# One block for both stages, and a last slot whose FFN chunks are accumulated tile by tile

## The chip, the cores and the metric

The kernel runs on one core of a Trainium2 chip. The metric is the time of one execution on the device, in microseconds. TensorE (PE in the rows) multiplies, VectorE (DVE), ScalarE (ACT) and GpSimd (POOL) do elementwise work, and SyncE (SP) issues every transfer between DRAM and the core's memory.

## What is computed

```python
xn = layernorm(x)                                  # x: 8 x 1024 x 512
local  = softmax(q k^T * scale) v                  # one head of 128, full attention
sparse = softmax(top-102-of-1024 of the scores) v  # another head, own q, k, v
mem    = [xp, softmax(xp bank^T) bank] @ mem_out_w + mem_out_b      # xp = xn @ memory_proj_w
pred   = gelu((xn @ pred_in + b) @ pred1 + b) @ pred2 + b
s = concat(local, sparse, mem, pred) @ warboss_w + warboss_b
g = silu(relu(xn @ w1 + b1) @ w2 + b2)             # FFN of width 2048
out = x + s * g
```

## The kernel before

Every product is done in a split form to keep float32 accuracy: `product` (lines 65 to 69) issues three matmuls, high by high, high by low and low by high. "Splitting" a value means that ScalarE writes it and its rounded high part, and VectorE or GpSimd subtract the one from the other for the low part.

**Stage 1** (`stage1`, from line 185) goes through the tokens in 16 halves of 512, two to each batch. `HALVES` is 16, `LAST` is 15. For each half TensorE works through a list of jobs, `JOBS` (`FIRST_JOBS` for half 0): mp and pi are projections, ql, qs, kl, ks, v01, v23 are queries, keys and values of the local and the sparse head, ms, wt and mo belong to the memory head, p1a, p1b, p2 to the prediction head, and tr0 to tr3 transpose the normalised tokens of the next half. Each job has one of six PSUM banks in turn; ScalarE counts `bank_read` when it has emptied one. VectorE splits what mp and pi give (`act_lo`, L606), then does the softmax of the memory head, splits the GELU output (`gelu_lo`) and the weights of the memory head (`act_hi`, for wt), then the four pieces of `xnT`, and at the end of half n normalises half n + 2 (`layer_norm_parts`, L608 to L645: statistics, then a chain of small instructions, then the scaling). The results go to DRAM scratch tensors: xnT, K/V, tiles and split FFN weights.

In the last halves work of stage 2 is interleaved. The first slot's search for the 102 largest scores is a generator, `rounds`, with 13 rounds; `next(rounds)` places one round of two MAX8 and two MATCH_REPLACE (later rounds have one of each).

**Stage 2** (`stage2`, from line 945) has 64 slots, one for each tile of 128 tokens. In a slot TensorE computes scores, four chunks of the FFN's first layer (`f1`, 12 matmuls into `hid`) and four of the second (`f2`, 12 matmuls into `acc`, three to each of four tiles), transposes probabilities, multiplies them with the values (`head_out`) and mixes the heads (`mix`). ScalarE and GpSimd make `h_hi` and `h_lo` from `hid`; these have two buffers, so chunk C waits until `f2` of chunk C - 2 is done. The FFN of a half of 512 tokens takes 16 chunks; at its end VectorE adds the bias (`sums_of_half`), ScalarE takes the tanh, VectorE makes the gate, and GpSimd multiplies and adds the residual. In the tail, tiles 0 and 1 are finished by GpSimd and 2 and 3 by VectorE.

Each stage is a block of its own. At the end of the first one all engines meet at a barrier, and SyncE gets there after it has issued its last store and waited for `xnT_st`. At the start of stage 2 SyncE waits for all tile stores and all K/V stores, and then loads `w2_1` and `w2_2`, and then `w1_0` for the third product. The order on each engine is the order of the code; nothing is scheduled.

## Time and profile before

| | us |
|---|---|
| median of 3 runs | 2564.87 (2563.07 to 2565.1) |
| the profiled execution | 2564.28 |
| its span | 2562.5 |
| TensorE busy | 2526.4 |
| VectorE busy | 2314.5 |
| ScalarE busy | 1357.4 |
| GpSimd busy | 1103.7 |

The span goes from the first to the last instruction. Stage 1 ends at about 502.4 us, stage 2 begins at 507.2. Matmuls are pipelined: their durations overlap, and what counts is the distance between the starts. In the table of waits each row names the waiting instruction, what released it, the sum, the number and the longest of these waits.

### The profile page before, as it was taken

The numbers are of one execution on the slowest core, as the hardware profiler recorded it, in microseconds if no ns is written. First come the engines' busy times: TensorE is split into PE (matmuls) and PEld (weight loads), VectorE is DVE, ScalarE is ACT, GpSimd is POOL, SyncE is SP. The second block draws the span as 40 slices with busy tenths as digits, with TensorE's granted clock in tenths as the row PEclk, the third lists the DMA queues.
The fourth block names the chain that finished last, engine by engine and source line by source line (L and its number), as shares of the span: only waits on it lengthen the run. The fifth ranks groups of instructions, "written<-read, shape, count | busy, mean of one in ns | idle before, by whom it ended". The sixth has DMA issues, their size and how long they took to land.

```text
span 2562.5 us, 36954 instructions
## 1 busy us (share of the span) xinstructions
PE 2526.4 (99%) x12884; PEld 2142.9 (84%) x12884; DVE 2314.5 (90%) x5179; ACT 1357.4 (53%) x2304; POOL 1103.7 (43%) x851
## 2 busy tenths in 40 slices
PE   7999999899999999999999999999999999999998
PEld 6888888788888888888888888888888888888887
DVE  8666666799999999999999999999999999999995
ACT  5777777654444444444444444444444444444443
POOL 3455544433444444444444444444444444444444
PEclk9999999999999999999999999999999999999999
DMA  7787888774665466546654665466546654665443
GB/s 250 302 301 282 311 308 334 298 260 157 210 220 198 165 210 218 197 164 213 215 198 165 214 215 199 165 214 215 198 165 214 214 197 165 214 215 199 166 157 110
DMA packets 164568, 551.79 MB, mean 215 GB/s; under 512 B 17888, under 2 KB 30880, under 8 KB 156064
## 3 DMA queue, kind: packets, MB, share of 16 engines
q1 hardware_dynamic: 164384, 549.43, 61.2%
q8 instruction: 104, 1.70, 0.3%
q14 instruction: 80, 0.66, 0.1%
HBM read 415.15 MB, written 134.22 MB: 214 GB/s over the span
## 4 chain that ended last, share of the span: by engine, by line
PE 95%; DVE 2%; DMA 1%; ACT 0%; issue 0%; SPq 0%; POOL 0%; ACTq 0%
PE acc L67 9%; PE acc L69 9%; PE acc L68 9%; PE hid L69 9%; PE hid L67 9%; PE hid L68 9%; PE ps L67 5%; PE o L69 5%; PE o L68 5%; PE o L67 5%; PE ps L68 5%; PE ps L69 5%; PE scores L1576 4%; PE scores L67 2%; PE scores L69 2%; PE scores L68 2%
## 5 line engine op out<-in xcount | busy, mean ns | idle before, releaser
L1313 POOL TENSOR_TENSOR h_lo<-h,h_hi 128x512 fp32r<-128x512 f32 x256 | 336.4, 1314 | 819.4 <-ACT h_hi L1209 819.4
L1443 DVE MAX8 ranks<-early 128x8 f32<-128x512 f32 x819 | 564.4, 689 | 13.0
L1463 DVE MATCH_REPLACE8 early<-ranks,early 128x512 f32<-128x512 f32 x756 | 511.0, 676 | 0.0
L1208 ACT ACTIVATE h<-hid,small 128x512 f32<-128x512 f32 x256 | 176.3, 689 | 503.4 <-PE hid L69 503.4
L67 PE MATMUL acc<-w,h_hi 128*128 128x512 f32 x1024 | 411.3, 402 | 0.0
L67 PE MATMUL hid<-xnT,w 128*128 128x512 f32 x1024 | 399.0, 390 | 1.9 <-DMA w<-ffn_scratch 1.3
L69 PE MATMUL acc<-w,h_lo 128*128 128x512 f32 x1024 | 399.7, 390 | 0.0
L68 PE MATMUL acc<-w,h_hi 128*128 128x512 f32 x1024 | 399.4, 390 | 0.0
L69 PE MATMUL hid<-xnT,w 128*128 128x512 f32 x1024 | 399.4, 390 | 0.0
L68 PE MATMUL hid<-xnT,w 128*128 128x512 f32 x1024 | 398.6, 389 | 0.0
L1313 POOL TENSOR_TENSOR pT_s<-pT,pT_s 128x512 fp32r<-128x512 f32 x256 | 327.0, 1299 | 41.0 <-ACT pT_s L1221 41.0
L1447 DVE MAX8 ranks<-early 128x8 f32<-128x512 f32 x441 | 298.1, 676 | 0.0
L1466 DVE MATCH_REPLACE8 early<-ranks,early 128x512 f32<-128x512 f32 x378 | 255.4, 676 | 0.0
L67 PEld LDWEIGHTS hid<-xnT,w 128*128 128x128 f32 x1024 | 192.5, 188 | 42.4 <-DMA w<-ffn_scratch 1.7
L69 PEld LDWEIGHTS acc<-w,h_lo 128*128 128x128 f32 x1024 | 192.2, 188 | 42.0
L68 PEld LDWEIGHTS hid<-xnT,w 128*128 128x128 f32 x1024 | 192.5, 188 | 40.0
L69 PEld LDWEIGHTS hid<-xnT,w 128*128 128x128 f32 x1024 | 192.3, 188 | 40.0
L68 PEld LDWEIGHTS acc<-w,h_hi 128*128 128x128 f32 x1024 | 193.1, 189 | 34.0
L67 PEld LDWEIGHTS acc<-w,h_hi 128*128 128x128 f32 x1024 | 192.8, 188 | 33.9
L445 POOL TENSOR_TENSOR tiles_out<-tiles_out 128x512 fp32r<-128x512 f32 x64 | 108.8, 1702 | 251.7 <-ACT tiles_out L538 232.7
L1209 ACT ACTIVATE h_hi<-hid,small 128x512 fp32r<-128x512 f32 x256 | 174.5, 682 | 0.0
L1336 POOL TENSOR_TENSOR gate<-gate,mixed 128x512 f32<-128x512 f32 x62 | 80.8, 1303 | 189.3 <-DVE gate L1396 182.2
(213 smaller groups left out, 5564.9 us busy)
## 6 DMA issues: line engine op xcount, KB each, us to landing
w<-ffn_scratch SPq DMA_DIRECT2D x512, 512.0 KB, 4.0
xnT_scratch<-xnT SPq DMA_DIRECT2D x16, 2048.0 KB, 13.7
kv_scratch<-kv_out SPq DMA_DIRECT2D x32, 1024.0 KB, 5.4
tile_scratch<-tiles_out SPq DMA_DIRECT2D x16, 2048.0 KB, 8.3
tl<-tile_scratch SPq DMA_DIRECT2D x64, 512.0 KB, 4.0
xnT<-xnT_scratch SPq DMA_DIRECT2D x60, 512.0 KB, 7.3
ffn_scratch<-ffn SPq DMA_DIRECT2D x16, 1024.0 KB, 6.6
values<-kv_scratch SPq DMA_DIRECT2D x16, 1024.0 KB, 6.4
```

Of the source, the lines that this page charges most:

```text
L67: nc.tensor.matmul(out, w_hi, x_hi, start=first, stop=False)
L68: nc.tensor.matmul(out, w_hi, x_lo, start=False, stop=False)
L69: return nc.tensor.matmul(out, w_lo, x_hi, start=False, stop=last)
L445: pool.tensor_tensor(value, value.bitcast(F32), hi.bitcast(F32), ALU.subtract).then_inc(ready, 1)
L1208: nc.scalar.activation(h32[:, c % 2, :], hid[:, :], ACT.Relu, bias=bias)
L1209: nc.scalar.activation(h_hi[:, c % 2, :], hid[:, :], ACT.Relu, bias=bias).then_inc(h_h, 1)
L1313: return nc.gpsimd.tensor_tensor(out_, value, hi_.bitcast(F32), ALU.subtract).then_inc(ready, 1)
L1443: l_step = count(nc.vector.max(top_l[:, own], larger[:, :]))
L1447: s_step = count(nc.vector.max(top_s[:, own_s], smaller[:, :]))
L1463: l_step = count(nc.vector.match_replace(larger[:, :], top_l[:, own], larger[:, :], LOWEST))
L1466: s_step = count(nc.vector.match_replace(smaller[:, :], top_s[:, own_s], smaller[:, :], LOWEST))
L1576: last = nc.tensor.transpose(scores[:, j * P:(j + 1) * P], prob[own][:, j * P:(j + 1) * P], ident[:, :])
```

## The change

Both stages now live in one block (`Programs` holds the functions of each engine), so the barrier and the two branches between them go. What it had guarded is guarded by semaphores: the first FFN product waits until `bank_read` shows that wt of the last half was read, and SyncE waits for the K/V stores only ahead of the first load of values.

```diff
+        with nc.Block() as block:
+            @block.tensor
+            def _(pe):
+                first.tensor(pe)
+                second.tensor(pe)
...
             sp.wait_ge(tiles_st, 16 * HALVES)
-            sp.wait_ge(kv_st, 32 * HALVES)
             load_w2(1, 1)
             load_w2(2, 2)
...
                 if m == 1:
                     load_tl(2, 2, 2)
+                    sp.wait_ge(kv_st, 32 * HALVES)
                     load_kv(U_VL, 0)
...
                     if C == 0:
+                        pe.wait_ge(shared.bank_read, PLACE[LAST, "wt"] + 1)
                         pe.wait_ge(shared.w10_first, 16)
```

TensorE around the seam, before: the end of v23, the branches, the sparse head's scores of slot 1 and the first FFN product.

```order
L69 MATMUL ps1<-wp_hi,xnT 128x256
L301 UNCONDITIONAL_BRANCH
L1521 UNCONDITIONAL_BRANCH [waits barrier_Pool_Activation_PE_DVE_SP_release]
L67 MATMUL scores<-ks,tl1 128x512 [waits tl1_first,el_ready]
...
L67 MATMUL hid<-xnT,w1_0 128x512 [waits xnT_first,w10_first]
```

The same place now.

```order
L74 MATMUL ps1<-wp_hi,xnT 128x256
L72 MATMUL scores<-ks,tl1 128x512 [waits tl1_first,el_ready]
...
L72 MATMUL hid<-xnT,w1_0 128x512 [waits xnT_first,w10_first,bank_read]
...
L1618 MATMUL scores<-ident,early 128x128 [waits pl_ready,sc_ready]
...
L72 MATMUL hid<-xnT,w1_1 128x512 [waits h_h,w11_first]
```

The barrier is gone and the order of the matmuls is the same.

**In stage 1** VectorE's order changes. Half 2 is normalised in three parts inside half 1 instead of in one piece ahead of it, and SyncE's load of x for half 3 (`load_half` in half 1) moves behind the first K/V store. In half 0 the four splits of the mixing weights are cut in two pairs around the GELU split, and ScalarE's tr jobs wait for one split each. In the last half the rounds of the search move: none between the splits of mp and pi, two after the maximum of the memory scores, one ahead of the split of wt. The last matmul of mo reads 128 rows instead of 64; VectorE sets the upper half of `bm_lo` to zero once.

```diff
-                second = layer_norm_parts(1)
+            parts = {0: layer_norm_parts(1), 1: layer_norm_parts(2)}
...
-                            if (n, name) == (LAST, "mp"):
-                                next(rounds)
...
                         if n == LAST:
                             next(rounds)
+                            next(rounds)
...
-                        if n == LAST - 1:
-                            next(rounds)
-                        if n == LAST:
-                            next(rounds)
+                    if n >= LAST - 1:
                             next(rounds)
...
-                        if n < LAST - 1:
+                    if 0 < n < LAST - 1:
                             layer_norm(n + 2)
...
-                                last = nc.tensor.matmul(dst, bm_lo[0:MEM, :], act_hi[0:MEM, WT, :], start=False,
-                                                        stop=True)
+                            last = nc.tensor.matmul(dst, bm_lo[:, :], act_hi[:, WT, :], start=False, stop=True)
```

VectorE from the end of half 0 to the memory scores of half 1, before.

```order
L626 BN_STATS small<-early 128x6 [waits x_in]
...
L640 SCALAR_TENSOR_TENSOR small<-small 128x4 [waits ln_step]
L644 TENSOR_SCALAR early<-early,small 128x512 [waits ln_step]
L644 TENSOR_SCALAR early<-early,small 128x512 x3
L606 TENSOR_TENSOR act_lo<-act32,act_hi 128x512 [waits bank_read] x2
L754 COPY mscore<-ps1 128x256 [waits job_done]
```

And now.

```order
L646 TENSOR_TENSOR act_lo<-act32,act_hi 128x512 [waits bank_read] x2
L653 ISA
L666 BN_STATS small<-early 128x6 [waits x_in]
...
L798 COPY mscore<-ps1 128x256 [waits job_done,ln_step]
...
L819 COPY we<-we 128x4x64 [waits wn_step]
L684 TENSOR_SCALAR early<-early,small 128x512 x4
L833 CAST gelu_hi<-gelu 128x1024 [waits bank_read]
```

The two splits moved ahead of the normalisation, and its parts lie behind them.

**In the last slot** the second layer of the FFN is done tile by tile: `f2` of all four chunks for tile 0, then for 1, 2 and 3. The last two chunks get buffers of their own in the half of `xnT` that is free by then, so ScalarE need not wait for `f2_done`. VectorE finishes each tile alone, with four instructions.

```diff
+        def h_of(C, c):
+            if C >= CHUNKS - 2:
+                return xnT[:, 0, c % 2, HI, :], xnT[:, 0, c % 2, LOW, :]
+            return h_hi[:, c % 2, :], h_lo[:, c % 2, :]
...
+            f2(C, c, h, (0,))
             f1(C + 2, c + 2, h)
             pe.wait_ge(mix_ready, m - 2)
             head_out(g, U_VS)
-                f2(C + 1, c + 1, h)
             f1(C + 3, c + 3, h)
             pe.wait_ge(at_l, g + 1)
             mix(m - 2, (m - 2) % TL_RING)
-                f2(C + 2, c + 2, h, (0, 1))
+            for i in (1, 2, 3):
+                f2(C + i, c + i, h, (0,))
             pe.wait_ge(mix_ready, m - 1)
             mix(m - 1, (m - 1) % TL_RING)
-                f2(C + 3, c + 3, h, (0, 1))
-                for t in (2, 3):
-                    f2(C + 2, c + 2, h, (t,))
-                    f2(C + 3, c + 3, h, (t,))
+            for t in (1, 2, 3):
+                for i in range(HC):
+                    f2(C + i, c + i, h, (t,))
...
+            def last_tile(t):
+                m = SLOTS - HTILES + t
+                sums_of_half(HALVES - 1, (t,))
+                dve.wait_ge(sum_ready, m + 1)
+                nc.vector.tensor_tensor(mixed_of(m), mixed_of(m), gate[:, t, :], ALU.mult).then_inc(last_prod, 1)
+                dve.wait_ge(last_prod, t + 1)
+                dve.wait_ge(tanh_ready, m + 1)
+                nc.vector.scalar_tensor_tensor(out=gate[:, t, :], in0=last_tanh(t), scalar=1.0, in1=mixed_of(m),
+                                               op0=ALU.add, op1=ALU.mult).then_inc(gate_ready, 1)
...
+            last_tile(0)
+            mix(SLOTS - 1)
+            last_tile(1)
+            last_tile(2)
+            last_tile(3)
```

VectorE's last instructions, before.

```order
L1391 TENSOR_TENSOR gate<-acc,b2 128x512 [waits out_st2,ffn_done]
L1499 SCALAR_TENSOR_TENSOR gate<-early,gate 128x512 [waits tanh_ready]
L1499 SCALAR_TENSOR_TENSOR gate<-sc1,gate 128x512 [waits tanh_ready]
L1391 TENSOR_TENSOR gate<-acc,b2 128x512 [waits out_st3,f2_done]
L1506 TENSOR_TENSOR gate<-gate,mixed 128x512 [waits gate_ready]
L1509 TENSOR_TENSOR gate<-gate,early 128x512 [waits xr_last0,last_prod]
L1499 SCALAR_TENSOR_TENSOR gate<-sc1,gate 128x512 [waits tanh_ready]
L1506 TENSOR_TENSOR gate<-gate,pT 128x512 [waits gate_ready]
L1509 TENSOR_TENSOR gate<-gate,early 128x512 [waits xr_last1,last_prod]
```

And now.

```order
L1436 TENSOR_TENSOR gate<-acc,b2 128x512 [waits out_st2,ffn_done]
L1545 TENSOR_TENSOR mixed<-mixed,gate 128x512 [waits sum_ready]
L1548 SCALAR_TENSOR_TENSOR gate<-sc1,mixed 128x512 [waits tanh_ready,last_prod]
L1555 TENSOR_TENSOR gate<-gate,early 128x512 [waits xr_last0,gate_ready]
L1436 TENSOR_TENSOR gate<-acc,b2 128x512 [waits out_st3,f2_done]
L1545 TENSOR_TENSOR pT<-pT,gate 128x512 [waits sum_ready]
L1548 SCALAR_TENSOR_TENSOR gate<-sc1,pT 128x512 [waits tanh_ready,last_prod]
L1555 TENSOR_TENSOR gate<-gate,early 128x512 [waits xr_last1,gate_ready]
```

The product with the mixed heads moved ahead of the tanh, and the tiles no longer interleave.

## Rows read from the trace of the kernel before

**Rows 1.** The page's busy line: busy time, share, number of instructions.

```profile
PE 2526.4 (99%) x12884; PEld 2142.9 (84%) x12884; DVE 2314.5 (90%) x5179; ACT 1357.4 (53%) x2304; POOL 1103.7 (43%) x851
```

**Rows 2.** Waits of TensorE: waiting instruction, releaser, sum, number, longest.

```profile
PE ps L825 <- DVE early L644: 12.0, 1, 12.0
PE scores L67 <- PEq L301: 4.8, 1, 4.8
PE ps L880 <- DVE act_lo L606: 2.8, 1, 2.8
PE ps L67 <- DVE act_hi L606: 2.5, 1, 2.5
PE hid L67 <- DMA w<-ffn_scratch: 1.3, 1, 1.3
PE ps L67 <- DVE gelu_lo L606: 1.2, 1, 1.2
```

**Rows 3.** Windows: length, busy time of each engine, granted clock, DMA share, GB/s.

```profile
880.00:1400.00 520.00, 520.00 (x2603) 440.57 (x2602) 507.75 (x1142) 251.19 (x403) 221.94 (x180) 1.00 0.58 197
...
507.00:511.50 4.50, 4.30 (x10) 3.46 (x11) 1.76 (x4) 1.02 (x1) 0.00 (x0) 0.50 0.82 226
```

**Rows 4.** Timeline of halves 1 and 2: start, duration, instruction, idle time before it.

```profile
60.09 0.30 PE L880 MATMUL ps<-bkT_s,act_hi 128*128 128x128 f32 x1 [2.79 <-DVE act_lo L606]
...
60.98 0.77 PE L67 MATMUL ps<-act_hi,sm_hi 128*128 128x512 f32 x1
...
80.10 2.47 DVE L626 BATCH_NORM_STATS2 small<-early 128x6 f32<-128x512 f32 x4
...
88.28 0.69 DVE L606 TENSOR_TENSOR act_lo<-act,act_hi 128x512 fp32r<-128x512 f32 x1
...
91.31 0.22 PE L880 MATMUL ps<-bkT_s,act_hi 128*128 128x128 f32 x1
```

**Rows 5.** SyncE's first K/V store and load of x; landing times of these loads.

```profile
59.37 0.37 SPq L386 DMA_DIRECT2D early<-in_L_attn_x  x1
...
76.40 0.37 SPq L399 DMA_DIRECT2D kv_scratch<-kv_out  x1
...
DMA to landing us min/median/max: 6.7/9.1/10.4
```

**Rows 6.** TensorE at mo of half 2.

```profile
106.04 0.39 PE L907 MATMUL ps<-act_hi,bm_hi 128*128 128x512 f32 x1
106.36 0.50 PE L908 MATMUL ps<-act_hi,bm_lo 64*128 64x512 f32 x1
...
107.00 0.28 PE L68 MATMUL ps<-wp_lo,xnT 128*128 128x256 f32 x1
```

**Rows 7.** The last half: one round between two splits, and mo.

```profile
475.56 0.68 DVE L701 MAX8 ranks<-early 128x8 f32<-128x512 f32 x1
...
478.08 0.68 DVE L606 TENSOR_TENSOR act_lo<-act,act_hi 128x512 fp32r<-128x512 f32 x1
...
493.44 0.47 PE L67 MATMUL ps<-act_hi,sm_hi 128*128 128x512 f32 x1 [2.46 <-DVE act_hi L606]
```

**Rows 8.** The seam: SyncE, landing of L378's two loads, TensorE.

```profile
503.63 1.63 SPq L378 DMA_DIRECT2D w<-ffn_scratch  x2
505.30 1.24 SPq L399 DMA_DIRECT2D kv_scratch<-kv_out  x1
...
DMA to landing us min/median/max: 9.1/9.5/10.0
...
507.20 0.77 PE L67 MATMUL scores<-ks,tl 128*128 128x512 f32 x1 [4.78 <-PEq L301]
...
523.55 0.50 PE L67 MATMUL hid<-xnT,w 128*128 128x512 f32 x1 [1.28 <-DMA w<-ffn_scratch]
```

**Rows 9.** The end: last matmul, one stretched instruction of VectorE, its last.

```profile
2551.81 0.39 PE L69 MATMUL acc<-w,h_lo 128*128 128x512 f32 x1
...
2552.82 1.74 DVE L1499 SCALAR_TENSOR_TENSOR gate<-sc,gate 128x512 f32<-128x512 f32 x1
...
2559.28 0.69 DVE L1509 TENSOR_TENSOR gate<-gate,early 128x512 f32<-128x512 f32 x1
```

More of the change, by code:

```diff
@@ L62, in jobs @@
     return FIRST_JOBS if n == 0 else JOBS
+ORDER = [(n, name) for n in range(HALVES) for name in jobs(n) if n < LAST or name[:2] != "tr"]
+PLACE = {job: KT + i for i, job in enumerate(ORDER)}
 def product(nc, out, w_hi, w_lo, x_hi, x_lo, first, last):
@@ L105, in build, with _ @@
             el_ready=sem("el_ready"), invl_ready=sem("invl_ready"), pl_ready=sem("pl_ready"))
-        stage1(nc, x, w, xnT_d, kv_d, tile_d, ffn_d, shared)
-        stage2(nc, x, xnT_d, kv_d, tile_d, ffn_d, shared, out)
+        first = stage1(nc, outer, x, w, xnT_d, kv_d, tile_d, ffn_d, shared)
+        second = stage2(nc, outer, x, xnT_d, kv_d, tile_d, ffn_d, shared, out)
+        with nc.Block() as block:
+            @block.sync
+            def _(sp):
+                first.sync(sp)
+                second.sync(sp)
+            @block.gpsimd
+            def _(pool):
+                first.gpsimd(pool)
+                second.gpsimd(pool)
+            @block.scalar
+            def _(act):
+                first.scalar(act)
+                second.scalar(act)
+            @block.vector
+            def _(dve):
+                first.vector(dve)
+                second.vector(dve)
+            @block.tensor
+            def _(pe):
+                first.tensor(pe)
+                second.tensor(pe)
+@dataclass
+class Programs:
+    sync: object
+    gpsimd: object
+    scalar: object
+    vector: object
+    tensor: object
 @dataclass
@@ L190, in stage1 @@
     kv_st, tiles_st = shared.kv_st, shared.tiles_st
-    LAST = HALVES - 1
-    ORDER = [(n, name) for n in range(HALVES) for name in jobs(n) if n < LAST or name[:2] != "tr"]
-    PLACE = {job: KT + i for i, job in enumerate(ORDER)}
     XP, PIN, WT = range(3)
@@ L947, in stage2 @@
+        return Programs(sync, gpsimd, scalar, vector, tensor)
+def stage2(nc, outer, x, xnT_d, kv_d, tile_d, ffn_d, shared, out):
     ident, ww_hi, ww_lo = shared.ident, shared.ww_hi, shared.ww_lo
```

2148 lines of the change are left out of this document (1067 added, 1081 removed).

## The prediction

> **What bounds the kernel now.** I read the page's busy line first. TensorE has 2526.4 us of work in a span of 2562.5 [rows 1], so all that any edit can take from waiting is 36.1 us; the rest would have to come from matmuls that get cheaper. The table of waits of TensorE says where the idle time is: 12.0 us before the first tile is normalised, 4.8 where one block ends and the next begins, 2.8 and 2.5 behind subtractions of VectorE, 1.3 behind a weight load, 1.2 behind one more subtraction [rows 2]. These sum to 24.6; the other 10 us lie behind the last matmul, at 2552.2. Between two such places TensorE never stops, and VectorE, though busy 507.75 us in a stretch of 520, has 12.25 us to spare there [rows 3]. So an edit pays where it moves TensorE's stream or shortens the end, and whatever it moves is kept to the end. The profiled execution took 2564.28 us around this span, 0.59 under the median of 2564.87; I sum against 2564.28.
>
> **Half 0.** The four splits of the mixing weights are cut in two pairs around the GELU split, so the product p2 starts up to 1.2 us earlier [rows 2]. But the next product but one, mo, waits for the split of wt, which follows ScalarE's copy and does not move, and half 1 waits for four splits of xnT behind it. TensorE waits a little later instead. I take 0; the bounds are 0 and 1.2.
>
 Behind it p2 and mo catch up with work of ScalarE that cannot start before the tile store has landed, and I count about 1.2 us of new short waits: 3.2 is left.
>
> But SyncE now issues the load of x for half 3 behind the first K/V store of half 1. That store went out at 76.40, about a microsecond earlier now (it follows GpSimd's splits): x at 75.8 instead of 59.37. From issue to landing this load takes 6.7 to 10.4 us [rows 5], so it is there at 82.5 to 86, most likely 83. The normalisation of half 3 began at 80.10 and its end, the split of mp, came at 88.28, 8.2 us later; some 1 us of that is a stretched instruction. So that split now starts at about 83 + 7.5 = 90.5 and ends at 91.2, and ms of half 2, at 91.31 before [rows 4], waits for it although TensorE is there at 88.1. A wait of 3 us has the length of the 2.79 that let the clock fall, so another 1.6 goes. **Sum of the start: 0.1 - 1.6 = about -1.5 us, a loss.** Bounds: -5 (x at 86) and +2 (x at 81, wait too short for the clock to fall).
>
> **The product mo in every half.** Its last matmul reads 64 rows; now it reads 128, the upper half against zeros. In the trace its neighbours are not 0.23 us apart: the full one starts at 106.04, the 64-row one at 106.36, and the second matmul of the next product at 107.00 [rows 6], 0.96 us in all. With three full matmuls it is 0.23 + 0.23 + 0.12 = 0.58, so 0.38 a half. It is hidden in half 0 and counted above in half 1 and below in half 15; 13 halves are left, in which TensorE never waits: **4.9 us**. The cover that must hold: from ms of one half round through VectorE, ScalarE and back is 28.3 us by the same timeline, the period of a half is 29.5 and becomes 29.1. The lower bound is 0, the upper 5.5.
>
> The Trainium skill ("TensorEngine Tiling (Array Packing)", Key Properties) says that "Mode switching requires drain"; by this rule the trace's gaps are two switches and go away. The skill's "TensorE: Matmul & The Clock Gate", section "Wait — 56ns, not 53.3ns?", gives a start-to-start time from the number of columns alone, 215.7 ns at 512, whatever the rows: by that one the edit brings nothing and the sum is 4.9 us smaller. The row above shows 0.32 and 0.42 us, so I go with the first.
>
> **The last half of stage 1.** One round of the search, 475.56 to 478.08, stood between the splits of mp and pi, and two rounds stood ahead of the split of wt, for which mo waits 2.46 us until 493.44 [rows 7]. Now none stands at the first place, two (5.0 us) beside ScalarE's exponents, and one ahead of wt. VectorE: maximum from 476.3, scores of the memory head to 479.95, two rounds to 485.0, weights of the memory head to 486.3 (486.0 before), GELU split to 488.3, one round to 490.2, wt split to 490.9. TensorE reaches mo at 491.1. mo and the two v products then run 7.3 us at full clock (8.9 before, half of it slow): stage 1's matmuls end at 498.4 instead of 502.4.
>
> **The seam.** Before, TensorE stood until 507.20 because SyncE's last store, 505.30, had to be issued, and then ran ten matmuls at 0.50 of the clock [rows 3, 8]. Now it runs on: scores and the first FFN product, 498.4 to 502.6, transposes to 503.5. The second FFN product needs the load of w1 that came at 503.63 and took 9.1 us (10.0 for w2) [rows 8], behind a store that starts from the wt split: it moves by the same 2.4 us as that split, to 501.2, and lands at 510.3. TensorE waits 6.8 us there, **a new wait in place of the barrier**, and restarts slowly: 12 matmuls in some 4.7 us to 515.0, where the product began before. Local scores 1.4, first half of the second layer 2.8: 519.2. The third FFN product started at 523.55, after 1.28 us for its weights. These are now asked for when the tile store has landed, not the K/V store, so they stand right behind the latter in the queue; at the pace of the first w1, 9.1 us for itself and the 2 MB store ahead of it, they are there at about 518. **Gain 523.55 - 519.2 = 4.3 us.** Queued behind the new wait: VectorE's maximum of slot 1 stands for 7 us until the local scores, so VectorE is only 3.1 us earlier, 1.2 behind TensorE; the probabilities it feeds had more than that in hand and it has some 0.7 us a slot to catch up. Bounds: 2.4 (only the shift of the w1 chain) and 7 (no slow restart, w1 a microsecond earlier).
>
> **The end.** TensorE's matmuls are the same in number, and the last one starts at 2551.81 before. The last output row of VectorE starts at 2559.28, since before it three tiles are finished at once and GpSimd's residual work shares the time: a 0.69 us instruction takes 1.74 while GpSimd runs [rows 9]. Now tile 0 is complete 11 us before the end, and 1, 2 and 3 are 2.7 us apart, while VectorE needs four instructions of 0.72, or 2.9. With a wait of about 0.4 at head_out, which now comes one product earlier than its transposed probabilities, tile 2 starts at 2549.9 and ends at 2552.8, tile 3 ends at 2555.7. What follows the last instruction is unchanged, 2562.5 - 2559.97 = 2.5. **Gain 4.3 us.** Bounds 3 and 5. The new places of the last two hidden chunks cost nothing while GpSimd's split of chunk 3, at about 2539.6, is ahead of its matmul at 2540.7; without that cover up to 1.
>
> **Sum:** 2564.28 + 1.5 - 4.9 - 4.3 - 4.3 = **2552.3, say 2552**. All terms at their better bound (2 + 5.5 + 7 + 5) give 2545; at their worse bounds (-5 + 0 + 2.4 + 3) 2564.
>
> **Rivals.**
> *The 64-row matmul is not what the gaps come from.* For it: a change of shape at the next product. Against it: 0.32 ahead of it too. 2557.
> *x comes early enough.* Before, DMA is idle ahead of that store, so x may have the engines almost alone; then ms of half 2 waits under 1.5 us, the clock stays, and the start gains 1 to 2. 2549.
> *The barrier's time moves wholly to the weight load.* If w1 lands no earlier than 512.7, the seam gives 2 at most. For it: the queue is full from 498 on. Against it: it was empty from 493.4. 2555.
> *VectorE becomes the bound (slower).* It has 12.25 us of slack in 520, about 0.75 a slot of 31.8. If the late restart in slot 1, or the same instructions in another place of the program, leave it behind, each slot's sparse probabilities come after TensorE asks for them. It decides from 0.75 us a slot; 1.0 us a slot would cost (1.0 - 0.75) x 63 = 16 us, more than all gains: 2568. Against it: no instruction of the slots changes and TensorE has never waited for them.
> *One block does not do what it says:* the seam keeps a barrier. Against it: in the order of the program the two branches are gone.
>
> **Chances.** Forecast 0.58, first rival 0.1, second 0.13, third 0.13, slower 0.03, the last 0.03. The range takes in the first three and half of the distance to the bounds: 2546 to 2558.5. What a measurement can tell here is about 0.2%, 5.1 us, so faster means under 2559.7: 0.91; within 0.06; slower 0.03.
>
> **What would show it.** Right: no wait at ms of half 1 and one of about 3 us at ms of half 2; 0.58 us from bm_hi's matmul to the second of v01; mo of half 15 without a wait; one wait of 6 to 7 us for w1 in the seam; last VectorE row near 3.4 us behind the last matmul. Wrong: any wait of TensorE between the third FFN product and the last slot, a wait for kv or values in slot 1, or VectorE rows over 1 us behind the last matmul.

## The result, and the profile after

| | before | after |
|---|---|---|
| median, us (20 runs each) | 2565.30 (2563.07 to 2567.40) | 2560.86 (2559.37 to 2562.53) |
| profiled execution, its own time / span, us | 2564.28 / 2562.5 | 2559.92 / 2558.1 |
| TensorE busy, us | 2526.4 | 2519.6 |

The ratio is 0.9982, 95% interval 0.9975 to 0.9988: 4.4 us faster, where the forecast was 12.9 from the median it started from (2564.87) and its range ended at 2558.5. The gain is real, but two thirds of what was forecast are missing.

First the waits of TensorE in the changed kernel (instruction, releaser, sum, number, longest), against [rows 2]:

```profile
PE ps L869 <- DVE early L684: 12.9, 1, 12.9
PE hid L72 <- DMA w<-ffn_scratch: 7.5, 1, 7.5
PE ps L72 <- DVE gelu_lo L646: 7.0, 2, 5.7
PE ps L924 <- DVE act_lo L646: 3.5, 1, 3.5
PE ps L938 <- DVE we L819: 0.8, 1, 0.8
PE ps L72 <- DVE act_hi L646: 0.7, 1, 0.7
```

The barrier (4.8 in [rows 2]) is gone and a wait of 7.5 for w1 stands in its place. The 2.8 behind act_lo is now 3.5 in another half. The 1.2 behind gelu_lo has become 7.0. The sum is 32.4 instead of 24.6, so TensorE waits longer than before and the gain comes from somewhere else.

Where, is told by the start times of the same instruction in both timelines. ms and mo are the first matmuls of these products, "product 3" is the third FFN product, "end" the span.

| us | first wait | mo, half 0 | ms, half 1 | ms, half 2 | ms, half 3 | ms, half 15 | product 3 | last matmul | end |
|---|---|---|---|---|---|---|---|---|---|
| before | 12.0 | 43.92 | 60.09 | 91.31 | 120.82 | 477.62 | 523.55 | 2551.81 | 2562.5 |
| after | 12.9 | 51.16 | 63.56 | 98.17 | 129.07 | 481.46 | 523.64 | 2552.14 | 2558.1 |
| difference | +0.9 | +7.2 | +3.5 | +6.9 | +8.3 | +3.8 | +0.1 | +0.3 | -4.4 |

Read from left to right: the start loses 8.3 us by ms of half 3; twelve halves give 4.4 back; the last half and the seam give 3.75; the end gives 4.7, less 0.2 in the slots. The 0.9 of the first column is no part of the change: over all profiles shown here that first wait is 11.8 to 13.0, and 12.9 also in a kernel whose start is that of before (b2_tail). Single profiles differ by more than that: b2_tail differs from before only in the last slot, and yet its ms of half 2 comes 2.3 us later and its product 3 2.75 us later than in the row of before. 0.9 of this is the first wait, and 1.4 comes from a slow clock that lasted longer in half 1 (its rows stand at e9_start_old below). So medians are compared wherever one decides.

**Half 0** is where the largest step lies. VectorE in the changed kernel (timeline: start, duration, instruction):

```profile
36.55 0.28 DVE L646 TENSOR_TENSOR bm_lo<-bm,bm_hi 64x128 fp32r<-64x128 f32 x1
36.84 1.31 DVE L825 TENSOR_TENSOR bm_lo<-bm 64x128 fp32r<-64x128 f32 x1
38.19 4.44 DVE L646 TENSOR_TENSOR ww_lo<-xnT_raw,ww_hi 128x512 fp32r<-128x512 f32 x2
42.55 1.75 DVE L833 CAST gelu_hi<-gelu 128x1024 fp32r<-128x1024 f32 x1
44.33 2.16 DVE L646 TENSOR_TENSOR gelu_lo<-gelu,gelu_hi 128x1024 fp32r<-128x1024 f32 x1
```

and GpSimd at the same time:

```profile
36.71 1.30 POOL L487 TENSOR_TENSOR tiles_out<-tiles_out 128x512 fp32r<-128x512 f32 x1 [7.06 <-ACT tiles_out L579]
37.96 1.35 POOL L487 TENSOR_TENSOR kv_out<-kv_out 128x512 fp32r<-128x512 f32 x1
39.28 2.80 POOL L487 TENSOR_TENSOR ffn<-ffn 128x1024 fp32r<-128x1024 f32 x1
42.04 3.38 POOL L487 TENSOR_TENSOR kv_out<-kv_out 128x512 fp32r<-128x512 f32 x2
```

In the kernel before, VectorE had:

```profile
35.67 0.28 DVE L606 TENSOR_TENSOR bm_lo<-bm,bm_hi 128x128 fp32r<-128x128 f32 x1
35.87 2.48 DVE L606 TENSOR_TENSOR ww_lo<-xnT_raw,ww_hi 128x512 fp32r<-128x512 f32 x4
38.28 0.68 DVE L787 CAST gelu_hi<-gelu 128x1024 fp32r<-128x1024 f32 x1
```

and GpSimd:

```profile
35.83 4.27 POOL L445 TENSOR_TENSOR tiles_out<-tiles_out 128x512 fp32r<-128x512 f32 x1 [7.06 <-ACT tiles_out L538]
```

The loser has changed. Before, GpSimd's instruction of 1.3 us took 4.27 while VectorE's four splits ran in 2.48. Now GpSimd runs at its own pace, and VectorE's two splits take 4.44, the zeroing of 64 rows 1.31 and the cast 1.75. The GELU split ends at 46.5 instead of 41.2, and TensorE goes on after 5.68 us of waiting, with a matmul of 0.77 us instead of about 0.39:

```profile
46.64 0.77 PE L72 MATMUL ps<-gelu_hi,sm_hi 128*128 128x512 f32 x1 [5.68 <-DVE gelu_lo L646]
```

The Trainium skill ("SBUF — State Buffer", section "SBUF: two separate sides") says of the ports that VectorE and GpSimd share that "whichever [...] starts first gets the pair for the whole instruction". The rows of the changed kernel agree in kind: who comes first is not slowed, and the other stands for the length of it. In the kernel before, GpSimd stands longer than for one instruction: its row begins at 35.83, inside that of bm_lo and 0.04 us ahead of the first split, and it ends only at 40.10. With its own 1.3 us it came in at about 38.8, behind all four splits (an estimate from these rows). The measurement decides: here a row of VectorE's instructions without a gap kept GpSimd out as a whole.

**The load of x.** SyncE in the changed kernel:

```profile
81.27 0.36 SPq L440 DMA_DIRECT2D kv_scratch<-kv_out  x1
81.68 0.47 SPq L424 DMA_DIRECT2D early<-in_L_attn_x  x1
```

VectorE and TensorE behind it:

```profile
90.20 2.47 DVE L666 BATCH_NORM_STATS2 small<-early 128x6 f32<-128x512 f32 x4 [5.49 <-DMA early<-in_L_attn_x]
...
98.17 0.30 PE L924 MATMUL ps<-bkT_s,act_hi 128*128 128x128 f32 x1 [3.51 <-DVE act_lo L646]
```

VectorE starts on the load 8.5 us after its issue. The store ahead of it was to go out at about 75.4 and goes at 81.27, since half 0 is late (in e8_half0_x, with half 0 on time, it goes at 75.27). After the wait of 3.51 the clock is down again; windows from the ms of half 2, first in the changed kernel and then in the kernel before (granted clock is the third number from the end):

```profile
98.17:102.67 4.50, 4.50 (x17) 3.88 (x18) 1.72 (x4) 2.14 (x4) 1.27 (x1) 0.62 1.05 417
```

```profile
91.31:95.81 4.50, 4.50 (x25) 3.88 (x24) 1.27 (x3) 3.15 (x8) 1.29 (x1) 1.00 1.02 372
```

**mo, the seam and the end** came within 0.6 us of the forecast in time. The matmuls of [rows 6] in the changed kernel, half 3:

```profile
143.80 0.40 PE L951 MATMUL ps<-act_hi,bm_hi 128*128 128x512 f32 x1
144.04 0.39 PE L952 MATMUL ps<-act_hi,bm_lo 128*128 128x512 f32 x1
144.26 0.28 PE L72 MATMUL ps<-wp_hi,xnT 128*128 128x256 f32 x1
144.38 0.28 PE L73 MATMUL ps<-wp_lo,xnT 128*128 128x256 f32 x1
```

0.58 us from the first to the last, instead of 0.96 in [rows 6]. The seam, against [rows 8]:

```profile
505.89 1.62 SPq L414 DMA_DIRECT2D w<-ffn_scratch  x2
507.56 1.25 SPq L440 DMA_DIRECT2D kv_scratch<-kv_out  x1
...
515.26 0.79 PE L72 MATMUL hid<-xnT,w 128*128 128x512 f32 x1 [7.50 <-DMA w<-ffn_scratch]
```

The end, against [rows 9]: tile 2 of VectorE up to 2552.8, tile 3 right behind it, no row stretched.

```profile
2552.09 0.69 DVE L1555 TENSOR_TENSOR gate<-gate,early 128x512 f32<-128x512 f32 x1
...
2552.14 0.39 PE L74 MATMUL acc<-w,xnT 128*128 128x512 f32 x1
...
2554.88 0.69 DVE L1555 TENSOR_TENSOR gate<-gate,early 128x512 f32<-128x512 f32 x1
```

### The profile page after: what moved, and what is told of

It is laid out like the page before. It is cut to its first block, busy times and chain, and to the rows that moved or that the text cites. A ratio compares the mean times of both kernels' runs of the same rounds, so it can differ in the third digit from the quotient of the medians.

```text
span 2558.1 us, 36958 instructions
## 1 busy us (share of the span) xinstructions
PE 2519.6 (98%) x12884; PEld 2144.0 (84%) x12884; DVE 2316.3 (91%) x5184; ACT 1357.9 (53%) x2304; POOL 1094.0 (43%) x847
## 4 chain that ended last, share of the span: by engine, by line
PE 95%; DVE 2%; DMA 1%; ACT 0%; POOL 0%; SPq 0%; issue 0%; ACTq 0%
PE acc L72 9%; PE hid L74 9%; PE hid L72 9%; PE acc L74 9%; PE acc L73 9%; PE hid L73 9%; PE o L74 5%; PE o L73 5%; PE o L72 5%; PE ps L72 5%; PE ps L74 5%; PE ps L73 5%; PE scores L1618 4%; PE scores L74 2%; PE scores L73 2%; PE scores L72 2%
## 5 line engine op out<-in xcount | busy, mean ns | idle before, releaser
L1269 ACT ACTIVATE pT_s<-scores 128x512 fp32r<-128x512 f32 x256 | 158.1, 618 | 0.0
## 6 DMA issues: line engine op xcount, KB each, us to landing
xnT_scratch<-xnT SPq DMA_DIRECT2D x16, 2048.0 KB, 13.5
```

Of the source, the lines that this page charges most:

```text
L1269: nc.scalar.activation(pT_s[:, j * HTILES:(j + 1) * HTILES, HI, t, :], scores[:, c].rearrange("p (t n) -> p t n", n=P), ACT.Copy)\
```

## The experiments

All of them in one table; the medians of before are those taken beside each group, and they differ by up to 1.0 us. The last three columns are starts in the one profiled execution. The experiments have 5 to 11 runs each, those of one kernel 0.7 to 5.5 us apart, and the intervals of neighbours overlap; so differences of 1 to 2 us between experiments are less sure than the large ones, and rest on the rows as much as on the medians.

| kernel | median, us | before beside it | ratio, 95% interval | mo, half 0 | mo, half 2 | product 3 |
|---|---|---|---|---|---|---|
| before | 2565.30 | | | 43.92 | 106.04 | 523.55 |
| after | 2560.86 | 2565.30 | 0.9982 (0.9975 to 0.9988) | 51.16 | 114.67 | 523.64 |
| e1_bm_one | 2559.36 | 2565.63 | 0.9974 (0.9964 to 0.9984) | 48.12 | 112.57 | 521.97 |
| e2_ww_four | 2562.32 | 2565.63 | 0.9987 (0.9978 to 0.9995) | 52.35 | 117.44 | 527.18 |
| e3_x_early | 2554.95 | 2565.63 | 0.9956 (0.9943 to 0.9968) | 51.29 | 109.92 | 518.72 |
| e4_ln_old | 2553.31 | 2565.63 | 0.9950 (0.9936 to 0.9963) | 50.70 | 107.90 | 517.21 |
| e6_two_blocks | 2561.18 | 2565.82 | 0.9983 (0.9974 to 0.9992) | 51.29 | 115.31 | 524.35 |
| e7a_bm_x | 2553.02 | 2565.82 | 0.9954 (0.9941 to 0.9966) | 48.18 | 108.00 | 517.90 |
| e8_half0_x | 2549.43 | 2565.82 | 0.9940 (0.9926 to 0.9953) | 43.70 | 103.24 | 512.52 |
| e9_start_old | 2552.05 | 2565.82 | 0.9946 (0.9934 to 0.9959) | 44.86 | 104.96 | 514.59 |
| b1_bm_two | 2569.09 | 2565.78 | 1.0012 (1.0002 to 1.0021) | 52.13 | 109.76 | 528.35 |
| b2_tail | 2561.81 | 2565.78 | 0.9982 (0.9973 to 0.9991) | 44.84 | 108.38 | 526.30 |
| e10_mo64 | 2555.40 | 2565.78 | 0.9958 (0.9946 to 0.9971) | 44.28 | 104.09 | 519.17 |
| e11_ffn_first | 2547.93 | 2565.78 | 0.9929 (0.9917 to 0.9942) | 44.36 | 103.68 | 511.49 |
| e12_rounds_old | 2552.22 | 2564.82 | 0.9949 (0.9937 to 0.9962) | 44.99 | 104.59 | 516.84 |
| e13_ffn_two_blocks | 2547.11 | 2564.82 | 0.9930 (0.9917 to 0.9944) | 44.02 | 103.41 | 510.13 |
| e14_pool_wt | 2546.97 | 2564.82 | 0.9928 (0.9915 to 0.9940) | 44.34 | 103.90 | 509.65 |

### What made half 0 late

**e1_bm_one**, from the changed kernel (rows 64 to 127 of bm_lo are then differences instead of zeros, which adds the product of two low parts):

```diff
-    subtract(bm_lo[0:MEM, :], bm[0:MEM, :], bm_hi[0:MEM, :])
-    nc.vector.tensor_tensor(bm_lo[MEM:P, :], bm[MEM:P, :], bm[MEM:P, :], ALU.subtract).then_inc(bm_split, 1)
+    subtract(bm_lo[:, :], bm[:, :], bm_hi[:, :]).then_inc(bm_split, 1)
     low_mixing((0, 1))
```

> Changed kernel, with one edit: bm_lo comes from one VectorE instruction of 128 rows again, instead of one of 64 rows and a second one that writes zeros in the other 64. The last matmul of mo keeps its 128 rows. (Theory A) The second short instruction is what lets GpSimd's subtractions of half 0 in between VectorE's splits: without it the first pair of ww_lo takes about 1.3 us instead of 4.44, gelu_hi 0.7 instead of 1.75, TensorE waits under 1.5 us for gelu_lo instead of 5.7, bm_hi's matmul of half 0 starts near 45.5 instead of 51.16, and the time is 2555 to 2556. (Rival B) The cut of the four ww_lo splits in two pairs is the cause: nothing moves by more than 0.5 us, 2561. (Rival C) GpSimd simply starts at another moment against VectorE than before, by the 0.9 us by which the start is later: 2561 too.

Measured: 2559.36, 1.5 us faster than the changed kernel and not 5. The contention did turn round. VectorE of this run:

```profile
36.15 0.28 DVE L646 TENSOR_TENSOR bm_lo<-bm,bm_hi 128x128 fp32r<-128x128 f32 x1
36.36 1.29 DVE L646 TENSOR_TENSOR ww_lo<-xnT_raw,ww_hi 128x512 fp32r<-128x512 f32 x2
...
38.28 2.20 DVE L646 TENSOR_TENSOR gelu_lo<-gelu,gelu_hi 128x1024 fp32r<-128x1024 f32 x1
40.41 4.53 DVE L646 TENSOR_TENSOR ww_lo<-xnT_raw,ww_hi 128x512 fp32r<-128x512 f32 x2
44.96 1.64 DVE L646 TENSOR_TENSOR act_hi<-act,act_hi 64x512 fp32r<-64x512 f32 x1
```

The first pair runs free (1.29) and gelu_lo ends at 40.5, as theory A says. But the second pair, which now stands behind the GELU split, meets GpSimd instead: 4.53 us where 1.28 would do (the changed kernel has them free of GpSimd at 46.42), and the split of wt behind it comes at 44.96. TensorE now waits for that split, 4.0 us until 46.70. So mo starts at 48.12 instead of the expected 45.5, and rival B (the cut in pairs) holds for that remainder.

**e2_ww_four** puts the four splits together again and keeps the two instructions for bm_lo:

```diff
-    low_mixing((0, 1))
+    low_mixing((0, 1, 2, 3))
 ...
-    if first(n):
-        low_mixing((2, 3))
```

> Changed kernel, with one edit: all four ww_lo splits stand ahead of the GELU split in half 0 again; bm_lo still has its two instructions. (Theory A) The contention stays and now lies over four splits: 7 to 9 us for them instead of 2.48 before, TensorE's wait for gelu_lo grows from 5.7 to 7 or 8, time 2562 to 2564. (Rival B) The cut in pairs is the cause: the four take 2.5 to 3 us, the wait for gelu_lo is 1 to 2 us, time 2556.

Measured: 2562.32; the four take 7.79 us, and the wait for gelu_lo is 7.0 us. The cut in pairs alone is not the cause; with the extra instruction in front it even saves 1.5 us.

**b1_bm_two** is the test from the other side, the kernel before with nothing but the second instruction:

```diff
-    subtract(bm_lo[:, :], bm[:, :], bm_hi[:, :]).then_inc(bm_split, 1)
+    subtract(bm_lo[0:MEM, :], bm[0:MEM, :], bm_hi[0:MEM, :])
+    nc.vector.tensor_tensor(bm_lo[MEM:P, :], bm[MEM:P, :], bm[MEM:P, :], ALU.subtract).then_inc(bm_split, 1)
```

> Kernel before, with one edit: bm_lo comes from two VectorE instructions, 64 rows of difference and 64 rows of zeros; its matmul still reads 64 rows. (Theory) The second short instruction alone turns the contention of half 0 round: VectorE's four ww_lo splits take 7 to 8 us instead of 2.48 and GpSimd's first subtraction 1.3 instead of 4.27, TensorE waits 6 to 7 us for gelu_lo, bm_hi's matmul of half 0 starts near 50 instead of 43.92. Half 1 gives some of it back, since its wait of 2.8 us behind the normalisation of half 2 goes: 2567.5 to 2569.5. (Rival) It was the later start or the cut in pairs after all: 2565.6.

Measured: 2569.09, 3.3 us slower, as expected, though mo of half 0 is 2 us later than expected. VectorE:

```profile
35.89 0.28 DVE L606 TENSOR_TENSOR bm_lo<-bm,bm_hi 64x128 fp32r<-64x128 f32 x1
36.18 1.30 DVE L779 TENSOR_TENSOR bm_lo<-bm 64x128 fp32r<-64x128 f32 x1
37.51 7.78 DVE L606 TENSOR_TENSOR ww_lo<-xnT_raw,ww_hi 128x512 fp32r<-128x512 f32 x4
```

GpSimd:

```profile
36.04 1.28 POOL L445 TENSOR_TENSOR tiles_out<-tiles_out 128x512 fp32r<-128x512 f32 x1 [7.07 <-ACT tiles_out L538]
```

One instruction on 64 rows, and the four splits take 7.78 us instead of 2.48; mo of half 0 starts at 52.13 instead of 43.92. Here the first wait was 12.2 against 12.0, so the later start of the changed kernel (rival C) is out as well. The starts show how GpSimd gets in. Before, ww_lo starts at 35.87, while the row of bm_lo (35.67, 0.28) has not ended, and GpSimd, ready at 35.83, stays outside for 4.27 us. Here the second instruction starts at 36.18, when the first (35.89, 0.28) has ended, and GpSimd's starts at 36.04 and goes first.

### What the late load of x costs

**e3_x_early**:

```diff
+    if n == 1:
+        load_half()
     sp.wait_ge(kv_l, 4 * n + 2)
     store_kv(0)
-    if n == 1:
-        load_half()
```

> Changed kernel, with one edit: SyncE issues the load of x for half 3 ahead of the first K/V store of half 1, so it waits only for the normalised tiles of half 2 (73.2) and goes out 8 us earlier than at 81.68. (Theory) Queueing behind that store is what makes VectorE stand 5.5 us: x is there by 82, ms of half 2 waits for nothing, TensorE keeps its clock, and the time falls by the 3.5 us of wait and about 1.5 of slow matmuls, to 2556. (Rival) The transfer itself takes longer at that place, or the splits of half 0 decide anyway: 2559 to 2561.

Measured: 2554.95, 5.9 us faster than the changed kernel, one more than expected. The load goes out at 73.94 and VectorE starts on it at 85.32, straight from its last xnT split. TensorE has no wait at ms of half 2, and mo of that half starts at 109.92 instead of 114.67. So one instruction's place in SyncE's queue costs 5.9 us, more than the whole change gains.

**e4_ln_old** undoes this whole part: normalisation of half 2 in one piece at the end of half 0, load of x at its old place.

```diff
-if n < LAST - 1 and n != 1:
+if n < LAST - 1:
     load_half()
 ...
-if n == 1:
-    load_half()
 ...
-parts = {0: layer_norm_parts(1), 1: layer_norm_parts(2)}
+parts = {0: layer_norm_parts(1)}
 ...
-    if 0 < n < LAST - 1:
+    if n < LAST - 1:
         layer_norm(n + 2)
```

> Changed kernel, with one edit: the normalisation of half 2 stands in one piece at the end of half 0 again and the load of x for half 3 at its old place, ahead of the wait for the K/V store. (Theory) ms of half 1 waits 2.8 us again behind the normalisation with slow matmuls after it, 4.4 in all, and ms of half 2 no longer waits 3.5 with its own slow matmuls, 5.0 in all: the time is 2560 to 2561, the same within 1 us. (Rival) The wait at ms of half 2 comes mostly from the lateness of half 0: then it is still there, and the time is 2564 to 2565.

Measured: 2553.31, 7.5 us faster than the changed kernel. Both expectations missed, because the 2.8 us of waiting at ms of half 1 do not come back: TensorE waits 0.3 there. Half 0 is late by 7 us, so in half 1 ScalarE and TensorE are late too, and the normalisation, 7.1 us of VectorE's time, runs from 55.98 to 63.1, beside their work. (With half 0 on time and the same order the wait is back at 2.8, in e9_start_old below.) With half 0 late, normalising in parts even loses: e4_ln_old is 1.6 us faster than e3_x_early, and from ms of half 1 to ms of half 2 it takes 29.20 us against 30.95, since the waits of 0.8 for we and 1.3 for gelu_lo, which the parts bring, are not there.

### Both together, and what each part is worth then

**e7a_bm_x** is e1_bm_one and e3_x_early in one.

> Changed kernel, with two edits: bm_lo from one VectorE instruction of 128 rows, and the load of x for half 3 issued ahead of the first K/V store of half 1. Alone they gave -1.5 and -6.0 us. If they add up: 2553.3. (Rival) The load decided the time of e1_bm_one's halves 2 and 3, so that the gain of half 0 (mo 3.0 us earlier there) shows fully only with the load out of the way: 2551.5 to 2552.5.

Measured: 2553.02. They add up (2553.3 expected), and the rival, a larger gain, does not show: the second pair of splits still meets GpSimd.

**e8_half0_x** adds the change of e2_ww_four to it: half 0 is then that of before, half 1 that of the changed kernel with the load in its right place.

> Changed kernel, with three edits: bm_lo from one instruction of 128 rows, all four ww_lo splits ahead of the GELU split (half 0 is then that of the kernel before), and the load of x for half 3 ahead of the first K/V store of half 1. (Theory) GpSimd's first subtraction is the one that is stretched again, mo of half 0 is at 44 to 45 instead of 51.2, and the gain that the normalisation in parts was to bring (4.4 us at ms of half 1, less 1.2) is kept: ms of half 3 at 118 to 119 and 2548 to 2550. (Rival) Half 0 loses the contention at its xnT splits (7.88 us for four in the kernel before) and half 1 waits for those and the GELU split: no better than e7a_bm_x, 2552 to 2553.

Measured: 2549.43, as the theory says. mo of half 0 is at 43.70, GpSimd's first row takes 4.27 again. The three edits together bring 11.4 us over the changed kernel: 5.9 for the load, and 5.5 (from e3_x_early to here) for half 0. That is more than the 8.9 by which the forecast missed, but the forecast had already counted 3.1 us of wait and 1.6 of slow clock for the load. Without these its sum is 2547.6, and e8_half0_x is 1.8 us above it. So of the deficit 5.5 us are half 0, 1.2 the load beyond its price, and about 2 the rest of the change. Against e7a_bm_x the cut in pairs is worth 3.6 us, once the extra instruction is gone.

**e9_start_old** has the start of before instead (the edits of e1, e2 and e4).

> Changed kernel, with the start of the kernel before: bm_lo from one instruction of 128 rows, four ww_lo splits ahead of the GELU split, the normalisation of half 2 in one piece at the end of half 0, x for half 3 loaded at its old place. Left of the change are the 128-row matmul, the last half, the one block and the end. (Theory) ms of half 1 waits 2.8 us behind the normalisation again; the time is the median of before less what those three brought (4.4 at the mo rows, 3.8 at the seam, 4.4 at the end, and nothing lost at the start): 2565.3 - 12.6 = 2552.7. (Rival) The late half 0 is even useful, as the cover of that normalisation (in e4_ln_old ms of half 1 waited only 0.3 us): then this is no faster than e4_ln_old, 2553.3, or slower.

Measured: 2552.05 for 2552.7 expected; TensorE waits 2.8 us for act_lo again, so the theory holds. The other three parts are therefore worth 13.8 us together beside this group's median of before, 13.5 by the terms of the forecast. Normalising in parts, with the load early, is worth the difference to e8_half0_x, 2.6 us by the medians, where the forecast took 3.2.

The profiles show that this value is not a fixed one. These are the 4.5 us from ms of half 1, behind the same wait of 2.8 us and with the same order on VectorE, in before, b2_tail and e9_start_old:

```profile
60.09:64.59 4.50, 4.50 (x17) 3.79 (x18) 1.72 (x4) 3.04 (x7) 1.28 (x1) 0.62 1.03 382
61.02:65.52 4.50, 4.50 (x15) 3.92 (x16) 1.72 (x4) 2.24 (x3) 1.27 (x1) 0.50 1.06 385
61.02:65.52 4.50, 4.50 (x24) 3.87 (x25) 1.72 (x4) 3.08 (x8) 1.29 (x1) 1.00 1.04 385
```

The granted clock is 0.62, 0.50 and 1.00, and from ms of half 1 to ms of half 2 it takes 31.22, 32.63 and 29.21 us. So the slow clock behind this wait costs 1.7, 3.1 or nothing, and what decides this was not tested. In the profile of e9_start_old, where the clock stays, the parts of e8_half0_x win only 0.6 us from mo of half 0 to ms of half 2 (44.80 against 45.37); the rest of the 2.6 is not shown to be theirs.

### The other parts

**e10_mo64**, from e8_half0_x:

```diff
-    last = nc.tensor.matmul(dst, bm_lo[:, :], act_hi[:, WT, :], start=False, stop=True)
+    last = nc.tensor.matmul(dst, bm_lo[0:MEM, :], act_hi[0:MEM, WT, :], start=False, stop=True)
```

> The kernel e8_half0_x with one edit: the last matmul of mo reads 64 rows of bm_lo and of wt again. (Theory) Each half that TensorE runs without a wait takes 0.37 us longer, from ms of half 3 to ms of half 15 twelve of them, and half 2 as well: 29.49 us a half instead of 29.12, and 4.4 to 5 us more in all, 2554 to 2554.5. (Rival) The gaps around it come from something else and stay: 2549.4.

Measured: 2555.40, 6.0 us slower. TensorE at mo of half 4, first here, then in e8_half0_x:

```profile
163.14 0.40 PE L947 MATMUL ps<-act_hi,bm_hi 128*128 128x512 f32 x1
163.47 0.49 PE L948 MATMUL ps<-act_hi,bm_lo 64*128 64x512 f32 x1
163.89 0.38 PE L72 MATMUL ps<-wp_hi,xnT 128*128 128x256 f32 x1
164.12 0.28 PE L73 MATMUL ps<-wp_lo,xnT 128*128 128x256 f32 x1
```

```profile
161.52 0.40 PE L947 MATMUL ps<-act_hi,bm_hi 128*128 128x512 f32 x1
161.75 0.39 PE L948 MATMUL ps<-act_hi,bm_lo 128*128 128x512 f32 x1
161.98 0.28 PE L72 MATMUL ps<-wp_hi,xnT 128*128 128x256 f32 x1
162.10 0.28 PE L73 MATMUL ps<-wp_lo,xnT 128*128 128x256 f32 x1
```

0.98 us against 0.58. The period of a half is 29.53 against 29.14, and sixteen times 0.39 are 6.2: the expected 4.4 to 5 counted too few halves, since in this kernel almost none of them waits elsewhere. The Trainium skill ("TensorEngine Tiling (Array Packing)", Key Properties), with its drain at a mode switch, is the rule that the rows bear out.

**b2_tail** is the kernel before with the end of the changed one (the edits behind `gates` of VectorE, `f2` in the last slot, the stores and GpSimd's two residuals).

> Kernel before, with the end of the changed kernel alone: the last slot's four chunks accumulated tile by tile, each tile finished by VectorE. (Theory) The last VectorE row stands 3.4 us behind the last matmul instead of 7.5 or so, and nothing ahead of the last slot moves: 2565.7 - 4.4 = 2561.3. (Rival) Part of that gain comes from the other state in which the changed kernel reaches its last slot: 2562.5 to 2564.

Measured: 2561.81, 4.0 us faster than before. From the start of the last matmul, 2554.73, to the end of the span, 2560.7, are 6.0 us; in the changed kernel 6.0, before 10.7. The interval, 0.9973 to 0.9991, does not part 4.4 from the rival's 2 to 3, but the profile does: the end has its full worth without the other parts. (Its product 3 is late, at 526.30, for the reasons given at the first table.)

**e6_two_blocks**:

```diff
-with nc.Block() as block:
-    @block.sync
-    def _(sp):
-        first.sync(sp)
-        second.sync(sp)
 ...
+for programs in (first, second):
+    with nc.Block() as block:
+        @block.sync
+        def _(sp):
+            programs.sync(sp)
 ...
```

> Changed kernel, with one edit: the programs of stage 1 and of stage 2 stand in two blocks again, one after the other; every instruction, order and wait in them stays as in the changed kernel. (Theory) TensorE stands at the barrier until SyncE has issued the last K/V store of stage 1 (507.6) and about a microsecond more, so scores and the first FFN product start near 509 instead of 502.6, at half the clock, and end at 516; the weights w1 have landed by then, and the second FFN product starts at about 517 instead of 515.3. The third one comes 2 us later: 2563. (Rival) The wait for w1 sets the seam anyway: no change within 0.5 us, 2561.

Measured: 2561.18, the same as with one block. The rival holds. Two of TensorE's waits:

```profile
PE scores L72 <- PEq L115: 6.6, 1, 6.6
...
PE hid L72 <- ACT h_hi L1253: 0.6, 1, 0.6
```

and its restart in the timeline:

```profile
510.06 0.77 PE L72 MATMUL scores<-ks,tl 128*128 128x512 f32 x1 [6.65 <-PEq L115]
```

TensorE waits 6.65 us at the barrier and then not at all for w1. From ms of half 15 (482.12) to product 3 (524.35) it takes 42.23 us; with one block it takes 523.64 - 481.46 = 42.18, and before it took 45.93. One block does bring the second FFN product forward, to 33.80 us behind ms of half 15 instead of 35.08. But there it stands right behind the wait of 7.5 us, and its first 3 us run at a granted clock of 0.50; with two blocks the slow stretch lies behind the barrier, over the scores, and the second product runs at 1.00. That takes the 1.3 us back.

**e12_rounds_old**, from e8_half0_x, puts the rounds of the last half where they were:

```diff
+    if (n, name) == (LAST, "mp"):
+        next(rounds)
 ...
     if n == LAST:
         next(rounds)
-        next(rounds)
 ...
-    if n >= LAST - 1:
+    if n == LAST - 1:
         next(rounds)
+    if n == LAST:
+        next(rounds)
+        next(rounds)
```

> The kernel e8_half0_x (2549.4) with one edit: in the last half the rounds of the search stand where the kernel before has them, one ahead of the split of mp, one behind the maximum, two behind the GELU split. (Theory) These moves are the whole gain of the seam: mo of the last half waits 2.4 us for the wt split again, the w1 chain starts from that split, and the time is 3.5 to 3.9 us longer, 2553.1. (Rival) The w1 load sets the time of the second FFN product from the queue and the moves bring under 2 us: 2550.5 to 2551.5.

Measured: 2552.22, 2.8 us slower than e8_half0_x, between theory and rival. mo of the last half waits 2.5 us again, and from ms of half 15 (471.39) to product 3 it is 45.45 instead of 512.52 - 470.04 = 42.48: 3.0 of the 3.75 us are these moves. The other 0.7 I did not part further.

**e11_ffn_first**, from e8_half0_x: in the last half the store of the FFN weights goes ahead of the first K/V store.

```diff
+    if n == LAST:
+        store_ffn()
     sp.wait_ge(kv_l, 4 * n + 2)
     store_kv(0)
-    sp.wait_ge(ffn_l, n + 1)
-    sp.dma_start(ffn_d[...], ffn[...]).then_inc(ffn_st, 16)
+    if n < LAST:
+        store_ffn()
```

> The kernel e8_half0_x with one edit: in the last half SyncE issues the store of the FFN weights ahead of the first K/V store. (Theory) The second FFN product waits 7.4 us for w1 only because its load is asked for when that store has landed, which stands behind a K/V store of 1 MB in the queue: it goes out 1.3 us earlier with nothing ahead of it, lands 2.5 to 3.5 us earlier, and the time falls by about as much, to 2546.5 or 2547. (Rival) The queue is full either way, and what w1 gains the third FFN product loses by its own weights, which wait for the tile store: 2549.

Measured: 2547.93, 1.5 us faster; the wait for w1 is 6.1 instead of 7.4. w1 is asked for at 490.95 instead of 494.44, so most of the 3.5 us are lost again on the way. That is between theory and rival.

**e13_ffn_two_blocks** is this kernel with two blocks.

> The kernel e11_ffn_first (2547.9) with one edit: two blocks. (Theory) The barrier lets TensorE go when SyncE has issued the last K/V store, 494.8 in e11, which follows the landing of the FFN store, and that is earlier here too; then TensorE waits about 5 us at the barrier instead of 6.1 for w1, and again the block costs nothing within 0.7 us: 2547.5 to 2548.6. (Rival) With w1 earlier the barrier is what comes last, and one block is worth 1.5 us or more: over 2549.4.

Measured: 2547.11, not slower than one block: 3.9 us at the barrier and 0.9 in two waits for weights behind it, where e11_ffn_first waits 6.1. One block is worth nothing that these runs show, in either kernel.

**e14_pool_wt**, from e11_ffn_first: in the last half GpSimd splits the FFN weights without waiting for wt.

```diff
-    if n >= LAST - 1:
+    if n == LAST - 1:
         pool.wait_ge(lo_ready, lo(n, "wt"))
```

> The kernel e11_ffn_first (2547.9) with one edit: in the last half GpSimd splits the FFN weights without waiting for VectorE's split of wt, so the FFN store can go 1.5 us earlier. (Theory) w1 comes about 1 us earlier and VectorE's round ahead of the wt split is lengthened a little by GpSimd's work: 2547 to 2547.5. (Rival) VectorE's GELU or wt split is stretched by GpSimd's, mo of the last half waits over 1 us, and the time is 2548.5 or more.

Measured: 2546.97, as the theory says in time, though not in its parts: mo of the last half waits 2.2 us, as the rival says, and the waits for w1 shrink from 6.1 to 2.6. With its interval of 0.9915 to 0.9940 it is the fastest kernel of this study, 18 us under before and 14 under the changed kernel, though e11 and e13 lie within a microsecond.

## Why the prediction missed

- **Half 0: "I take 0; the bounds are 0 and 1.2".** This is the step that failed. The forecast priced only the cut of the splits, and of bm_lo only its matmul; the second VectorE instruction did not appear in the sum at all, nor did the pairs' new neighbours on GpSimd. It was there to be seen: the trace of before had a GpSimd row of 4.27 us beside a 2.48 us row of VectorE, and I used just that pattern for the end [rows 9]. Measured: mo of half 0 7.2 us later, 0.9 of it the run's late start, and 5.5 us of the kernel's time (e3_x_early to e8_half0_x). b1_bm_two shows that the extra instruction suffices, e2 that the cut in pairs saves 1.5 us beside it, e8_half0_x that it costs 3.6 without it.
- **Half 1.** The wait of 2.79 us at ms is gone, as forecast, and the short new waits came (0.8 for we, 1.3 for gelu_lo). But most of this was not the edit's doing: with half 0 late the wait vanishes with the old order too (0.3 us in e4_ln_old). Where half 0 is on time, the edit is worth 2.6 us by the medians for 3.2 forecast. Two terms of that were off. The short new waits are 2.1 us and not 1.2 (0.8 for we, 1.3 for gelu_lo, in e8_half0_x too). And the 1.6 for the slow clock turned out as 1.7, 3.1 and 0 in three executions with the same wait.
- **The load of x.** Right in kind, and the wait has its size (3.5 for "about 3"), with the slow clock behind it (1.8 us: ms of half 2 to ms of half 3 takes 30.90 instead of 29.12 in e3_x_early). Its place was off: the store goes out at 81.27 and not 75.4, since half 0 carried it along. In place of **the sum of the start, "-1.5 us", bounds -5 and +2**, stand -8.3 at ms of half 3, or -7.4 without the late start, beyond the bound. Most of what is missing is half 0, 5.5 us; the load costs 5.9 by e3_x_early, for the 4.7 counted.
- **mo, 4.9 us.** Right in kind and nearly in size: 0.367 a half (356.80 us from ms of half 3 to ms of half 15 before, 352.39 after, over twelve), where 0.38 was forecast. The rival that gave it nothing is excluded by e10_mo64.
- **Last half and seam, 4.3 us.** 3.75 measured, w1's wait 7.5 for 6.8. The reason was only half right. I credited the pair; it is the rounds (3.0), and the block is worth nothing: the weights land no earlier, and what it brings forward goes in the slow clock behind the longer wait (e6_two_blocks). The rival "the barrier's time moves wholly to the weight load" describes this, though not its price of 2.
- **The end, 4.3 us.** Right: 4.7 by the profile, 4.0 by b2_tail's medians.
- **VectorE as the bound.** TensorE waits for nothing between product 3 and the end, as forecast; product 3 to last matmul is 2028.50 us for 2028.26 before.

## What to carry to other kernels

Where VectorE and GpSimd work on the same memory at the same time, price every VectorE instruction that an edit adds or moves by what GpSimd is doing in that microsecond, not by its own 0.3 us: one short instruction put in front of four others cost 3.3 us here (b1_bm_two). Where one engine issues all transfers in the order of its program, a load belongs right behind the last thing that it really needs (here the normalised tile, so that it goes out at 73.94), and not behind a store that another engine releases. And before a barrier is removed, ask what data the first work behind it waits for: if that lands no earlier, the barrier may cost nothing, as it did here twice.

## What the runs showed that I had not expected

- GpSimd and VectorE do not share evenly. When VectorE's instructions follow one another without a gap, a GpSimd instruction that becomes ready stays out for the whole row of them (4.27 us for 1.3, in before, e8_half0_x and e9_start_old; 3.08 in e1_bm_one, where the row is shorter). When it gets in once, at a gap of one instruction, it nearly keeps its pace through five instructions (1.3 to 1.7 us for 512 columns), and VectorE takes 1.95 us for each split of 0.62 (7.78 us for four in b1_bm_two, 7.79 in e2_ww_four). That the gap between bm_lo and the zeroing is what lets it in is read from the start times in the kernels shown; no run changed the gap alone.
- The same contention has two prices. On GpSimd's side it cost 3 us in the kernel before, and TensorE has no wait behind it; on VectorE's side it put mo of half 0 back by 6 to 8 us.
- A late stage can be a cover. With half 0 late by 7 us, 2.8 us of waiting in half 1 went away by themselves, so b1_bm_two is only 3.3 us slower for 8.2 us lost at mo of half 0. By the profiles ms of half 1 is 5.3 us later than before, and ms of half 2 only 3.7, since the clock stays at 1.00 there.
- A wait does not fix what the clock costs. Behind the same wait of 2.8 us TensorE lost 1.7, 3.1 and 0 us to the slow clock in three executions (before, b2_tail, e9_start_old).
